# Where TensorE's jumps stand when a mixture of experts goes from one expert to the next

### What is the reference?

```python
x = x + tanh(g_xattn) * cross_attention(layernorm(x), ctx)      # 2 x 2048 tokens of 512, 77 keys
t = layernorm(x)                                                # T = 4096 tokens, E = 8 experts
probs = softmax(t @ router_gate)                                # top 2, weights normalized
top_g, tok_idx = top_k(gates.T, 1280)                           # each expert keeps up to 1280 tokens
xe = t[tok_idx]
h = silu(xe @ gate_w) * (xe @ up_w)                             # 512 -> 2048
ye = (h @ down_w) * top_g                                       # 2048 -> 512
out = x + tanh(g_ffn) * scatter_add(ye, tok_idx)
```

### What was edited?

A chunk's body is divided in two: `first_block` is one of the first two units (with the transposes and the tally that stand behind it), `rest_of_chunk` is everything after them. The loop of an expert is written out with jumps: a body per width holds the rest of the pair's first chunk and its whole second chunk; then a compare goes to `goes_on`, which does units 0 and 1 of the next pair and jumps back to the body, or to `ends`, which does unit 0 of the next expert and jumps to that expert's head. The head (`begin`) does the next expert's unit 1, reads its number of tokens and goes down the branch tree. The pair loop is a register, incremented and compared in a block beside the two heads. The first expert's unit 0 stands ahead of everything. TensorE's wait for the expert's transposed rows stands ahead of unit 0, without the increment that followed it.

```diff
@@ -1312,30 +1312,31 @@
 
                         pe.wait_ge(xT_split, t - 2)
                     transpose_rows(y[:, t, :], first_banks[t % 3])
-                def chunk(slots, par, e, k, w):
+                def first_block(q, par, e, k, w):
+
+                    m = e * PAIRS + k
+                    u0 = m * (2 * UNITS) + w * UNITS
+                    if q == 0:
+                        pe.wait_ge(w_split, m * 6 + (3 * w + 3))
+                    gate_and_up(q, w, par, u0, *BLOCKS[0], UNIT[q][2], gate_done, up_done)
+                    if q in ROWS_AT[w]:
+                        j = ROWS_AT[w][q]
+                        pe.wait_ge(row_in[j], m * 16 + 16)
+
+                        pe.wait_ge(xT_split, m * XPREP + (ST + j))
+                        transpose_rows(xrow[j])
+                    if w == 1 and q == 0:
+                        tally_piece(table_bank, k, e * NP + (k + NP), hot, facts)
+
+                def rest_of_chunk(slots, par, e, k, w):
 
                     m = e * PAIRS + k
                     u0 = m * (2 * UNITS) + w * UNITS
                     y0 = m * (2 * ST) + w * ST
                     start = BLOCKS[1][0]
                     third = slots - 2 * P if slots > TAIL else slots
-                    pe.wait_ge(w_split, m * 6 + (3 * w + 3))
-
-                    def next_rows(q):
-
-                        if q in ROWS_AT[w]:
-                            j = ROWS_AT[w][q]
-                            pe.wait_ge(row_in[j], m * 16 + 16)
-
-                            pe.wait_ge(xT_split, m * XPREP + (ST + j))
-                            transpose_rows(xrow[j])
-
-                    for q in range(NM):
-                        c0, width = BLOCKS[0] if q < NI else (start, third - start)
-                        gate_and_up(q, w, par, u0, c0, width, UNIT[q][2], gate_done, up_done)
-                        next_rows(q)
-                        if w == 1 and q == 0:
-                            tally_piece(table_bank, k, e * NP + (k + NP), hot, facts)
+                    for q in range(NI, NM):
+                        gate_and_up(q, w, par, u0, start, third - start, UNIT[q][2], gate_done, up_done)
                     if slots > TAIL:
                         for q in range(NM, UNITS):
                             gate_and_up(q, w, par, u0, third, 2 * P, UNIT[q][2], tail_gate_done, tail_up_done)
@@ -1356,38 +1357,79 @@
                         else:
                             pe.sem_inc(tail_down_done[t - MT], 1)
 
-                def expert(slots, par, e):
-
-                    with pe.Fori(0, PAIRS) as k:
-                        for w in range(2):
-                            chunk(slots, par, e, k, w)
-
-                def dispatch(choices, filled, name):
+                def only_pe(label):
+
+                    return nc.body(label, valid_engines=[pe.engine])
+
+                def to_width(choices, filled, name):
 
                     half = len(choices) // 2
                     sides = [(f"{name}_if_over_{choices[half - 1]}", choices[half:]),
                              (f"{name}_if_up_to_{choices[half - 1]}", choices[:half])]
                     pe.br_cond(filled > choices[half - 1], on_true=sides[0][0], on_false=sides[1][0])
                     for label, side in sides:
-                        with nc.body(label, valid_engines=[pe.engine]):
+                        with only_pe(label):
                             if len(side) > 1:
-                                dispatch(side, filled, name)
+                                to_width(side, filled, name)
                             else:
                                 pe.br(f"{name}_{side[0]}")
 
-                with pe.Fori(0, E // 2) as p:
-                    for par in range(2):
-                        e = p * 2 + par
-                        filled = pe.value_load(n_kept[0:1, bass.ds(e, 1)], min_val=0, max_val=T)
-
-                        wait_alone(pe, xT_split, e * XE + ST)
-                        choices = list(range(BLOCKS[1][0] + LEAST, CAP + 1, STEP))
-                        dispatch(choices, filled, f"width{par}")
-                        for slots in choices:
-                            with nc.body(f"width{par}_{slots}", valid_engines=[pe.engine]):
-                                expert(slots, par, e)
-                                pe.br(f"expert{par}_end")
-                        nc.switch_bb(f"expert{par}_end")
+                pair, turn = pe.alloc_register("pair"), pe.alloc_register("turn")
+                choices = list(range(BLOCKS[1][0] + LEAST, CAP + 1, STEP))
+                names = ("even", "odd")
+
+                def expert_now(par):
+
+                    return pe.snap(pair, min_val=0, max_val=E // 2 - 1) * 2 + par
+
+                def turn_now(least, most):
+
+                    return pe.snap(turn, min_val=least, max_val=most)
+
+                def begin(par):
+
+                    e = expert_now(par)
+                    first_block(1, par, e, 0, 0)
+                    filled = pe.value_load(n_kept[0:1, bass.ds(e, 1)], min_val=0, max_val=T)
+                    pe.reg_mov(turn, 0)
+                    to_width(choices, filled, names[par])
+
+                pe.reg_mov(pair, 0)
+                pe.wait_ge(xT_split, ST)
+                first_block(0, 0, 0, 0, 0)
+                pe.br("even_expert")
+                with only_pe("even_expert"):
+                    begin(0)
+                with only_pe("odd_expert"):
+                    begin(1)
+                with only_pe("next_pair"):
+                    pe.reg_add(pair, pair, 1)
+                    pe.br_lt(pair, E // 2, on_true="even_expert", on_false="last_pair")
+                with only_pe("last_pair"):
+                    pe.br("experts_done")
+                for par in range(2):
+                    for slots in choices:
+                        name = f"{names[par]}_{slots}"
+                        with only_pe(name):
+                            e, k = expert_now(par), turn_now(0, PAIRS - 1)
+                            rest_of_chunk(slots, par, e, k, 0)
+                            for q in range(NI):
+                                first_block(q, par, e, k, 1)
+                            rest_of_chunk(slots, par, e, k, 1)
+                            pe.reg_add(turn, turn, 1)
+                            pe.br_lt(turn, PAIRS, on_true=f"{name}_goes_on", on_false=f"{name}_ends")
+                        with only_pe(f"{name}_goes_on"):
+                            e, k = expert_now(par), turn_now(1, PAIRS - 1)
+                            for q in range(NI):
+                                first_block(q, par, e, k, 0)
+                            pe.br(name)
+                        with only_pe(f"{name}_ends"):
+                            e = expert_now(par) + 1
+
+                            pe.wait_ge(xT_split, e * XE + ST)
+                            first_block(0, 1 - par, e, 0, 0)
+                            pe.br(("odd_expert", "next_pair")[par])
+                nc.switch_bb("experts_done")
 
 
 # ---- launch: one core; inputs and outputs as the reference has them ----
```

### What does the profiler show before the change?

How to read it: one execution, slowest core, us unless ns; L and a number is a source line. 1 busy time by engine, 2 the same in 40 slices (tenths; PEclk the granted TensorE clock), 3 DMA queues, 4 the chain that set the end, 5 groups by cost and what they waited for, 6 DMA issues and landing times.

```text
span 2618.5 us, 35952 instructions
## 1 busy us (share of the span) xinstructions
PE 2447.7 (93%) x12142; PEld 2065.4 (79%) x12143; DVE 1359.3 (52%) x2280; ACT 825.0 (32%) x1431; POOL 295.1 (11%) x382
## 2 busy tenths in 40 slices
PE   8965999989997999989997999998999799989996
PEld 6634888878886888878886889887888688878885
DVE  3645545445554555545554444454666455545554
ACT  3744222233223333332222222232333333333232
POOL 1212000030001100030001200003000300030002
PEclk9985999999998999999999999999999899999998
DMA  4532211142212311141111412114211411142113
GB/s 173 194 137 77 61 60 52 40 98 61 60 49 59 86 60 60 48 94 48 60 56 41 90 36 60 45 35 106 68 60 48 94 60 57 48 104 61 60 56 41
DMA packets 121740, 183.65 MB, mean 70 GB/s; under 512 B 7374, under 2 KB 73934, under 8 KB 121579
## 3 DMA queue, kind: packets, MB, share of 16 engines
q1 hardware_dynamic: 101643, 133.52, 15.7%
q0 software_dynamic: 20000, 48.77, 9.6%
HBM read 144.52 MB, written 40.37 MB: 71 GB/s over the span
## 4 chain that ended last, share of the span: by engine, by line
PE 84%; issue 4%; POOL 2%; DMA 1%; DVE 0%; POOLq 0%; ACT 0%; DVEq 0%; ACTq 0%
PE py L1286 10%; PE py L1288 9%; PE py L1287 9%; PE pg L1286 9%; PE pg L1288 9%; PE pg L1287 9%; PE pu L1288 9%; PE pu L1287 9%; PE pu L1286 9%; PE px L1279 2%; POOL out_dram L1113 2%; PE table_bank L157 1%; DMA out_dram<-y,scatter_now 1%; POOL xrow L1093 0%; DMA y<-xn_rows,gather_row 0%
## 5 line engine op out<-in xcount | busy, mean ns | idle before, releaser
L1145 ACT ACTIVATE h_hd<-hfull 128x512 fp32r<-128x512 f32 (+1 forms) x384 | 215.4, 561 | 1111.9 <-DVE hfull L1199 1111.9
L1254 DVE TENSOR_TENSOR y<-py,y 128x512 f32<-128x512 f32 x560 | 379.5, 690 | 328.0 <-PE py L1288 324.1
L1286 PE MATMUL pg<-xT_hd,wg_hd 128*128 128x512 f32 (+7 forms) x1216 | 451.1, 371 | 83.2 <-issue 83.2
L1199 DVE TENSOR_TENSOR hfull<-silu,pu 128x512 f32<-128x512 f32 (+1 forms) x384 | 228.4, 595 | 527.6 <-PE pu L1288 527.6
L1288 PE MATMUL pg<-xT_hd,wg_rs 128*128 128x512 f32 (+7 forms) x1216 | 440.5, 362 | 0.0
L1287 PE MATMUL pg<-xT_rs,wg_hd 128*128 128x512 f32 (+7 forms) x1216 | 440.4, 362 | 0.0
L1286 PE MATMUL py<-wd_hd,h_hd 128*128 128x512 f32 x1088 | 432.3, 397 | 3.4 <-DVE y L1252 3.4
L1288 PE MATMUL pu<-xT_hd,wu_rs 128*128 128x512 f32 (+7 forms) x1216 | 435.2, 358 | 0.0
L1286 PE MATMUL pu<-xT_hd,wu_hd 128*128 128x512 f32 (+7 forms) x1216 | 435.0, 358 | 0.0
L1287 PE MATMUL pu<-xT_rs,wu_hd 128*128 128x512 f32 (+7 forms) x1216 | 434.9, 358 | 0.0
L1288 PE MATMUL py<-wd_hd,h_rs 128*128 128x512 f32 x1088 | 425.3, 391 | 0.0
(11 more groups left out here) (218 smaller groups left out, 2049.0 us busy)
## 6 DMA issues: line engine op xcount, KB each, us to landing
w_raw<-in_L_ffn_gate_w_dram SPq DMA_DIRECT2D x65, 512.0 KB, 3.4
w_raw<-in_L_ffn_up_w_dram SPq DMA_DIRECT2D x65, 512.0 KB, 3.6
w_raw<-in_L_ffn_down_w_dram SPq DMA_DIRECT2D x65, 512.0 KB, 3.6
xg<-in_x_dram SPq DMA_DIRECT2D x8, 1024.0 KB, 11.0
out_dram<-x SPq DMA_DIRECT2D x8, 1024.0 KB, 5.1
xn_rows<-xn SPq DMA_DIRECT2D x8, 1024.0 KB, 4.4
out_dram<-in_x_dram SPq DMA_DIRECT2D x1, 2560.0 KB, 16.3
xrow<-xn_rows,gather_now POOLq DMA_INDIRECT x96, 3.7
```

The lines of the kernel that those rows point to most:

```text
L1145: nc.scalar.activation(h_hd[:, it, bass.ds(c0, width)], hfull[:, 0:width], ACT.Copy)\
L1199: nc.vector.tensor_tensor(hfull[:, 0:width], silu[:, 0:width], pu[q % 2][:, 0:width], ALU.mult).then_inc(hfull_done, 1)
L1254: nc.vector.tensor_tensor(y[:, t, :], py[t % 2][:, :], y[:, t, :], ALU.add)\
L1286: nc.tensor.matmul(dst, lhd, rhd, start=(n == 0), stop=False)
```

### What were the times without the change?

| | |
|---|---|
| time, median of 3 | 2619.09 us |
| profiled execution, its own time | 2620.27 us |
| its span | 2618.5 us |
| TensorE matmuls busy | 2447.7 us (93%) |
| VectorE busy | 1359.3 us (52%) |
| ScalarE busy | 825.0 us (32%) |
| GpSimd busy | 295.1 us (11%) |
| mean granted TensorE clock | 0.966 |
| chain that ended last | TensorE 84%, issue 4%, GpSimd 2%, DMA 1% |
| idle before the first gate product (line 1286), put down to issue | 83.2 us in 8 places, longest 16.5 |

### Did it help?

Change in run time: -0.46%.

The kernel after takes 2605.95 us (median of 5 runs, 2604.74 to 2608.66) against 2619.09 us: ratio 0.9954, 95% interval 0.9939 to 0.9968, so it is 13 us faster. The profiled execution took 2608.66 us, its span is 2606.8 us.

What follows compares the result with a forecast made beforehand. TensorE, busy 93% of the span, sets the expert stage's time, with GpSimd's scatters as floor under the first copy; 25 us saved less 6 for waits and lower clock leaves 19: 2600 us, 2590 to 2615 in 8 of 10 cases.

Steps and rivals of the forecast that it cites:

- The floor under the first copy: At changes of expert, GpSimd's scatters keep VectorE's first copy into y until about 34.5 us after the old expert's last matmul.
- the earlier copies: First copies into y come earlier: 5, 11, about 4 us for even experts, 2 odd together, 3 first; 25 us saved.
- The lower clock behind the new wait: TensorE waits at the third down product, then restarts slowly in some expert changes, about 2 us each; 6 us taken off.
- Which jumps mattered: Between experts, jumps spread over two units of 24 matmuls, about 5.4 us each, so most of 83.2 us of gaps vanish.
- the pair loop's extra jump: Ahead of an even expert's first matmul, the pair loop's compare and jump back add about 5.9 us idle.
- the jump back inside an expert: Next pair's first matmul starts 0.22 us after the one before, so TensorE's sequencer runs ahead enough to hide one jump.
- The pair loop's rival: In an expert's 24 turns, each shows a third of a 5.9 us jump: 47 us lost, 2647 us; slower 0.10.

### Why was the prediction right, and what it got wrong?

**The main cause.** The change took 61.6 of 83.2 us of idle time out of TensorE's way from one expert to the next, but only 13 us of the kernel's time, because the first copy of an expert's down sums into `y` waits for GpSimd to scatter the old expert's rows. In the kernel after it starts 34.2 to 35.1 us after the old expert's last matmul in all seven changes of expert, and TensorE stands waiting for it for 2.6 to 8.4 us each time. With half the scatters left out on both sides the same change is worth 66 us (2608.1 us before, 2541.93 us after).

**The floor under the first copy: right.** The forecast took a floor of about 34.5 us and priced the earlier copies at 5, 11 and 4 us for the even experts, 2 us for the odd ones together and 3 us for the first: 25 us. The trace shows 5.3, 10.8, 3.8, 1.5 and 3.4 us: 24.7 us. The floor itself moves a little with the kernel: where GpSimd released the copy in the variants with one part of the change undone, it started 32.6 to 36.1 us after the last matmul.

**The lower clock behind the new wait: right in kind and price, half in number.** The forecast took off 6 us, what three restarts of nine slow matmuls at about 2 us each come to. Six of the seven changes of expert paid, 1.2 to 2.7 us each and 13.2 us in all. In five of them, behind waits of 3.2 to 8.4 us, the clock was granted at 0.50 (1.2 GHz) from the first matmul on, for 11 to 13 matmuls at 0.43 us instead of 0.23; in expert 3, behind the wait of 2.6 us, it fell to 0.50 only after six matmuls, for seven. Expert 5 lost nothing more, because before the change it already waited 2.19 us at this place and ran at the lower clock behind it:

```profile
1800.17 0.50 PE L1286 MATMUL py<-wd_hd,h_hd 128*128 128x512 f32 x1 [2.19 <-DVE y L1252]
```

This is the term of the sum that was too small: 24.7 - 13.0 = 11.7 us were left between the two profiled executions (13 us by the medians) where 25 - 6 = 19 were forecast. With 20 unused matmuls per change of expert to fill the wait, the loss behind the copies went to -0.5 us, so the wait was its cause; the kernel took 2605.16 us all the same, since its first copies came 11.8 us later, in part through new issue gaps of 3.07 and 4.01 us. The Trainium skill (TensorE: Matmul & The Clock Gate, The HAM clock gate) says that the clock falls to 1.2 GHz when TensorE idles and stands at 2.4 GHz when it is busy; the granted clock of 0.50 behind the waits and 1.00 where they were filled agrees.

**Which jumps mattered: only half right.** The forecast laid the saving to jumps that run behind units 0 and 1, and priced the pair loop's extra jump at 5.9 us. It took from the jump back inside an expert, which shows no idle time, that TensorE's sequencer runs far enough ahead to hide one jump. The trace doesn't bear that reading out: in the 20 us around that jump back (905 to 925 us) no packet moves on `q8 instruction`, the queue whose packets stand in TensorE's gaps (told of in the last section), so the row doesn't show one being hidden. Jumps to other code were hidden only in part: after the change the way from unit 0 to unit 1 shows no gap and the branch tree behind unit 1 still shows 1.8 to 4.5 us.

How much each part is worth was measured by undoing one or both:

| units 0 and 1 ahead of the tree | compare by the heads | issue gaps of gate products, us | time, us | ratio to the kernel before |
|---|---|---|---|---|
| no | no | 59.9 | 2611.05 | 0.9966 (0.9953 to 0.998) |
| yes | no | 38.3 | 2605.53 | 0.995 (0.9931 to 0.9968) |
| no | yes | 40.6 | 2601.53 | 0.9923 (0.9904 to 0.9943) |
| yes | yes | 21.6 | 2605.95 | 0.9954 (0.9939 to 0.9968) |

All four have the expert's loop written out with jumps and the two heads side by side; that form alone took even experts' gaps from 13.8 to 16.5 us down to 8.35 to 13.25 us and saved about 9 us, which the forecast didn't see. The compare by the heads saves some 9 us more on top of that form; the two intervals lie apart. For the units ahead of the tree no gain is shown: with them alone, and with both parts, the interval overlaps that of the form alone. Either part shortens the gaps, but with one of them GpSimd already releases most of the seven first copies, six with the units alone and four with the compare alone. Moving the units on top of the compare bought nothing that can be measured: it turned gaps of about 5 us ahead of unit 0 into waits of up to 8.4 us for the copy, and those bring the lower clock.

**The pair loop's rival: didn't happen.** The forecast's strongest way to slower (2647 us) was a part of a jump shown in each of the 24 turns of an expert's loop. After the change TensorE shows no issue gap there: all seven issue gaps of gate products, 21.6 us together, lie ahead of unit 2 of experts 1 to 7, right behind the branch tree.

### What carries over to other kernels?

Before taking idle time out of an engine's path between two stages, look for the chain that runs beside it and measure when that chain releases the next buffer, counted from the same event: the distance to that point is all that can be saved. A gap that turns into a wait at such a release is not free for TensorE: here six of the seven waits of 2.6 to 8.4 us cost 1.2 to 2.7 us more behind them, at the lower clock. So the way need be shortened only so far that TensorE arrives as the buffer comes free; that this is also faster isn't shown, since the kernel with 9.4 us of such waits took 2601.53 us and the one with 37.3 us took 2605.95 us, and their intervals just overlap. Here the other chain was worth far more: the scatters held back 53 of 66 us.

### What did the runs show of the hardware?

- A change of place by jumps costs TensorE far more than its branches suggest. From one loop to another through a tree of some five compares it stood idle for 8.0 to 8.3 us, or 13.8 to 16.5 us with one compare and jump more. The Trainium skill (Advanced Engine Details and Errata, Control Flow Timing) gives about 108 ns for a compare and branch; by estimate six of those take 0.65 us, and the gaps here are many times that, so on such a way that figure alone doesn't give the cost.
- The idle time goes with packets of 16 KB on a queue that the profile calls `q8 instruction` (69 of them, 1.13 MB, in the kernel before). The profile doesn't say which engine the queue serves. Between the old expert's last few matmuls and the first of the new one it moved three packets for each odd expert (8.0 to 8.3 us idle), five for experts 2 and 6 (14.17 and 13.79 us) and six for expert 4 (16.49 us): 2.7 to 2.8 us of idle time for each packet. The line of the queue (packets, MB, share) for experts 1, 2 and 4 of the kernel before, from 549 to 557.66, from 830.54 to 844.71 and from 1425.7 to 1442.75 us:

```profile
q8 instruction: 3, 0.05, 2.4%
...
q8 instruction: 5, 0.08, 2.9%
...
q8 instruction: 6, 0.10, 2.8%
```

- In the traces of all eight kernels, every gap of over 1 us put down to issue ahead of a gate or up product of the experts ends 1.3 to 2.5 us after the end of such a packet. Gaps in the middle of the straight code of unit 2 hold one packet each: 4.01 and 3.07 us with the filling matmuls, 2.95 and 2.93 us in the two kernels with units 0 and 1 behind the tree. The Trainium skill also says (Runtime: NRT & Kernel Launch, Instruction fetch mechanics) that a taken branch to code outside the loaded stretch has to wait for a DMA fetch of that code; the packets in the gaps agree. That the gaps are waits for these packets is read from this agreement, since no run changed the packets alone.
- Queued matmuls hide such a packet only in part. With the 24 matmuls of unit 0 ahead, one packet in that time left no gap before unit 1 (expert 1 of the kernel after, from 548.19 us); three packets left 4.4 to 4.6 us (even experts, with the pair loop's compare put behind all the loops).
- The same way costs different amounts by the form of the code around it: with the units behind the tree, odd experts' gaps were 8 us in the kernel before and 4.3 to 4.5 us with the loop written out and the heads and the compare side by side. With the loop written out and the compare far away, experts 2 and 6 had gaps of 8.35 and 8.69 us instead of 14.17 and 13.79 us, and three instruction packets instead of five. What in the form takes packets away wasn't tried apart.
- Waits of 1.02 us (kernel before) and 1.18 us (the compare alone by the heads) at the down products left the granted clock at 1.00; one of 1.79 us (there too) was followed by eight matmuls at 0.43 us and one of 2.19 us (kernel before) by seven, at a granted clock of 0.50.
